# Products of a GRU, attention and expert kernel in two halves of 64 output partitions each

### What does this kernel compute?

```python
def step(h, xs):
    xzt, xrt, xht = xs
    z = jax.nn.sigmoid(xzt + h @ U_z + vz)
    r = jax.nn.sigmoid(xrt + h @ U_r + vr)
    hh = jnp.tanh(xht + r * h @ U + vh)
    h_new = (1.0 - z) * h + z * hh
    return (h_new, h_new)
...
x = x + attn_mean(scan(step, x))                      # causal mean over the positions
y = (shared(x) + top2_of_8_experts(x, cond)) / 3
h = rms(y)
y = y + causal_attention(h @ wq.T, h @ wk.T, h @ wv.T) @ wo.T   # 16 heads, first 32 features zeroed
x = x + y + top2_of_4_experts(rms(y))
```

### What was edited?

Every product is issued as two, each with half of the weight's columns, and each writes half of the output's partitions (0 to 63, 64 to 127). Transposes stay one instruction over the whole array. The products with zeros use 64 columns of weights and write 64 partitions, with the same number of streamed columns. `WHEN`, `FILL`, `FILL_AFTER` and `FILL_LATE` have new values; `FILL` sums to 255,712 columns instead of 262,240, `FILL_AFTER` to 10,976 instead of 10,112.

```diff
     "act.exps": (
-        (147, 149, 149.01, 150, 150.01, 151, 151.01, 152, 152.01, 153, 153.01, 154, 154.01, 155, 155.01, 156,),
...
+        (151, 153, 153.01, 154, 155, 155.01, 156, 157, 157.01, 158, 159, 159.01, 160, 161, 161.01, 162,),
...
-FILL_LATE = 226
+FILL_LATE = 239
...
             def mm(o, w, r, start=True, stop=True):
-                return pe.matmul(o, w, r, start=start, stop=stop, skip_group_check=True)
+
+                n = w.shape[1] // 2
+                pe.matmul(o[0:P // 2], w[:, 0:n], r, start=start, stop=stop, skip_group_check=True)
+                return pe.matmul(o[P // 2:P], w[:, n:], r, start=start, stop=stop, skip_group_check=True)
 
             def transpose(o, x):
                 return pe.transpose(o, x, ident)
 
+            def stream(o, n, start=False):
+                pe.matmul(o, idle[:, 0:P // 2], idle[:, 0:n], start=start, stop=True, skip_group_check=True)
+
             def filler(bk, n):
                 while n > 0:
-                    mm(bk[:, P:P + min(n, 3 * P)], idle[:, 0:P], idle[:, 0:min(n, 3 * P)], start=False)
+                    stream(bk[0:P // 2, P:P + min(n, 3 * P)], min(n, 3 * P))
                     n -= 3 * P
...
             def warm(n):
                 for _ in range(n):
-                    mm(b1[:, 0:3 * P], idle[:, 0:P], idle[:, :])
+                    stream(b1[0:P // 2, 0:3 * P], 3 * P, start=True)
```

More of the change, by code:

```diff
@@ L31 @@
     "act.exps": (
[8 rows of a table removed]
[8 rows of a table added]
     ),
     "act.mixture": (
[L42 to L49, removed]
+        (184, 189, 191, 195, 201, 208,),
+        (258, 261, 263, 265, 269, 272,),
+        (337.01, 339, 341, 342, 345, 348,),
@@ L50 @@
+        (404, 406, 407, 408, 413, 417,),
+        (468, 470, 473, 474, 477, 480,),
+        (533, 534, 535, 536, 537, 538,),
+        (580, 603, 606, 609, 616, 617,),
+        (619, 620, 621, 622, 623, 624,),
     ),
     "act.part1": (
[8 rows of a table removed]
[8 rows of a table added]
     ),
     "act.qkv": (
[L62 to L66, removed]
@@ L67 @@
-        (432, 446, 446.01, 447, 447.01, 448,),
-        (499, 508, 509, 511, 512, 513,),
-        (551, 562, 563, 564, 565, 566,),
+        (108, 121, 121.01, 122, 123, 123.01,),
+        (185, 202, 204, 205, 205.01, 207,),
+        (254, 273, 273.01, 274, 275, 275.01,),
+        (317.01, 334, 335, 335.01, 337, 338,),
+        (378, 391.01, 392, 395, 395.01, 396,),
+        (448, 465, 465.01, 466, 467, 467.01,),
+        (514, 525, 526, 527, 528, 531,),
+        (555, 570, 571, 572, 573, 576,),
@@ L70 @@
     ),
     "act.spreads": (
[8 rows of a table removed]
[8 rows of a table added]
     ),
     "dve.attention": (
[8 rows of a table removed]
[8 rows of a table added]
     ),
     "dve.gate": (
[8 rows of a table removed]
[8 rows of a table added]
     ),
     "dve.mixture": (
[L102 to L109, removed]
+        (197, 198, 199, 213, 214, 216, 218,),
@@ L110 @@
+        (265, 266, 267, 275, 276, 277, 278,),
+        (343, 344, 345, 350, 351, 352, 355,),
+        (409, 410, 411, 419, 420, 421, 422,),
+        (475, 476, 478, 482, 483, 484, 485,),
+        (552, 553, 554, 567, 569, 570, 572,),
+        (615, 616, 617, 625, 626, 627, 628,),
+        (638, 640, 641, 647, 648, 649, 650,),
     ),
     "dve.part1": (
[8 rows of a table removed]
[8 rows of a table added]
     ),
     "dve.prefix": (
[L122 to L129, removed]
+        (64, 65, 66, 67,),
+        (128, 131, 132, 133,),
+        (193, 194, 195, 196,),
+        (257, 258, 259, 260,),
+        (320, 321, 322, 322.01,),
+        (383, 384, 385, 385.01,),
+        (447, 448, 450.01, 451.01,),
+        (511, 513, 516,),
     ),
     "dve.qkv": (
-        (105, 106, 112,),
-        (177, 178, 184,),
-        (233, 234, 240,),
@@ L135 @@
[L135 to L139, removed]
+        (109, 110, 118,),
+        (185, 186, 192,),
+        (255, 256, 262,),
+        (318, 319, 329,),
+        (379, 380, 387,),
+        (449, 450, 460,),
+        (514, 515, 526,),
+        (578, 579, 583,),
     ),
     "dve.router": (
[8 rows of a table removed]
[8 rows of a table added]
     ),
     "dve.setup": (
-        (0, 2, 4, 6, 7, 8, 8.01, 9, 10, 11, 12, 13, 14, 15, 16,),
+        (0, 2, 4, 6, 7, 8, 8.01, 9, 12, 13, 14, 15, 16, 17, 18,),
@@ L153 @@
     ),
     "pe.mixture": (
[13 rows of a table removed]
[13 rows of a table added]
     ),
     "pe.part1": (
[16 rows of a table removed]
[16 rows of a table added]
     ),
     "pe.qkv": (
[L188 to L191, removed]
-        (376,),
-        (446.01,),
-        (509,),
-        (638,),
+        (121,),
+        (201,),
+        (270,),
+        (334,),
+        (392,),
+        (465,),
+        (540,),
+        (637,),
     ),
     "pe.scores": (
[12 rows of a table removed]
[12 rows of a table added]
     ),
     "pe.values": (
[18 rows of a table removed]
[18 rows of a table added]
     ),
@@ L233 @@
         (19, 20, 21, 22,),
-        (29, 30, 31, 32,),
+        (31, 32, 33, 34,),
         (42, 43, 44, 45,),
         (53, 54, 55, 56,),
-        (65, 66, 67, 68,),
+        (66, 67, 68, 69,),
         (77, 78, 79, 80,),
@@ L242 @@
         (2, 3, 4, 6,),
-        (13, 14, 15, 16,),
-        (24, 25, 26, 28,),
+        (13, 14, 15, 17,),
+        (25, 26, 27, 29,),
         (36, 37, 38, 39,),
-        (48, 49, 50, 51,),
-        (60, 61, 62, 63,),
-        (72, 73, 75, 76,),
-        (84, 85, 87, 88,),
+        (48, 49, 50, 52,),
+        (60, 61, 62, 64,),
+        (72, 73, 74, 75,),
+        (84, 85, 86, 88,),
     ),
@@ L252 @@
         (12, 18,),
-        (33, 34,),
+        (24, 30,),
         (41, 46,),
         (57, 58,),
-        (69, 70,),
+        (65, 70,),
         (81, 82,),
@@ L272 @@
         (5,),
-        (17,),
-        (27,),
+        (16,),
+        (28,),
         (40,),
-        (52,),
-        (64,),
-        (74,),
-        (86,),
-    ),
-}
-FILL_AFTER = (0, 768, 0, 0, 0, 0, 0, 0, 0, 0, 0, 0, 0, 0, 0, 0, 0, 0, 0, 0, 0, 0, 0, 0, 928, 0, 0, 0, 0, 928, 0, 0, 0,
+        (51,),
+        (63,),
+        (76,),
+        (87,),
+    ),
+}
+FILL_AFTER = (0, 0, 0, 800, 0, 0, 0, 0, 256, 0, 0, 0, 0, 0, 0, 0, 0, 768, 0, 0, 0, 0, 0, 256, 0, 0, 0, 0, 384, 0, 0,
[4 rows of a table added]
               0, 0, 0, 0, 0, 0, 0, 0, 0, 0, 0, 0, 0, 0, 0, 0, 0, 0, 0, 0, 0, 0, 0, 0, 0, 0, 0, 0, 0, 0, 0, 0, 0, 0, 0,
               0, 0, 0, 0, 0, 0, 0, 0, 0, 0, 0, 0, 0, 0, 0, 0, 0, 0, 0, 0, 0, 0, 0, 0, 0, 0, 0, 0, 0, 0, 0, 0, 0, 0, 0,
[5 rows of a table removed]
-FILL_LATE = 226
[1 row of a table added]
+FILL_LATE = 239
 FILL = {1: 0, 2: 1024, 3: 992, 4: 1024, 5: 992, 6: 1024, 7: 992, 8: 1024, 9: 1024, 10: 1024, 11: 1024, 12: 1024,
```

### What does the profiler show before the change?

The page is one execution under the profiler, slowest core; times in us unless marked ns, Lnnn a source line. Parts: engine busy times, 40 slices in busy tenths (PEclk is TensorE's granted clock), DMA queues, the critical chain, the costliest instruction groups (busy, mean ns, idle before and its releaser), DMA issues.

```text
span 565.2 us, 12850 instructions
## 1 busy us (share of the span) xinstructions
PE 555.5 (98%) x4645; PEld 497.8 (88%) x4645; DVE 306.8 (54%) x1709; ACT 256.9 (45%) x1159; POOL 88.3 (16%) x107
## 2 busy tenths in 40 slices
PE   9999999999999999999999999999999999999996
PEld 7777888788899898998989989999999999898885
DVE  3433555455656565565556655565555665662533
ACT  2233333335444453446444454355444556464551
POOL 3000001500051005100150005100231005106101
PEclk9999999999999999999999999999999999999998
DMA  8000000000000000000000000000000000000000
GB/s 344 11 2 1 2 1 2 2 1 2 1 2 1 6 2 2 0 2 6 2 2 1 7 1 2 1 2 6 1 2 1 2 6 2 1 6 1 1 2 9
DMA packets 2079, 6.32 MB, mean 11 GB/s; under 512 B 224, under 2 KB 1376, under 8 KB 1760
## 3 DMA queue, kind: packets, MB, share of 16 engines
q1 hardware_dynamic: 2016, 5.51, 2.6%
HBM read 4.99 MB, written 0.52 MB: 10 GB/s over the span
## 4 chain that ended last, share of the span: by engine, by line
PE 95%; DMA 2%; DVE 1%; ACT 1%; issue 0%; SPq 0%; POOL 0%; DVEq 0%
PE b L543 35%; PE bk_r L543 27%; PE bk_h L543 18%; PE bk_z L543 11%; PE b L546 4%; DMA ffn_sb<-ffn 2%; ACT p_t L944 0%; POOL rs L1373 0%; DVE ao_m L1223 0%; ACT xn_f L955 0%; DVE nmax L1203 0%; DVE base L1317 0%; ACT gf L959 0%; ACT ge L886 0%; DVE xn L1237 0%
## 5 line engine op out<-in xcount | busy, mean ns | idle before, releaser
L856 ACT ACTIVATE tr<-bk_r 128x4 f32<-128x4 f32 x256 | 44.4, 173 | 145.4 <-PE bk_r L543 144.3
L997 DVE SCALAR_TENSOR_TENSOR g_in<-tr,hist 128x4 f32<-128x4 f32 x256 | 43.2, 169 | 96.8 <-ACT tr L856 94.8
L543 PE MATMUL bk_z<-hist,u_half 128*128 128x4 f32 x510 | 92.9, 253 | 0.0
L543 PE MATMUL bk_r<-kept,u_half 128*128 128x4 f32 x510 | 92.4, 252 | 0.0
L861 ACT ACTIVATE th<-bk_h 128x4 f32<-128x4 f32 x256 | 44.4, 174 | 103.9 <-PE bk_h L543 102.7
L543 PE MATMUL bk_h<-idle 128*128 128x384 bf16 (+6 forms) x460 | 91.4, 302 | 0.0
L543 PEld LDWEIGHTS bk_r<-new,u_half 128*128 128x128 f32 x510 | 77.8, 190 | 14.9 <-DVE new L1004 1.3
L543 PEld LDWEIGHTS bk_h<-g_in,u_half 128*128 128x128 f32 x512 | 77.4, 190 | 15.2 <-DVE g_in L997 1.5
L1004 DVE SCALAR_TENSOR_TENSOR new<-tz,th 128x4 f32<-128x4 f32 x256 | 42.1, 164 | 83.0 <-ACT th L861 80.3
L543 PE MATMUL bk_h<-g_in,u_half 128*128 128x4 f32 x512 | 79.8, 226 | 0.0
L543 PE MATMUL bk_r<-new,u_half 128*128 128x4 f32 x510 | 78.6, 225 | 0.7 <-DVE new L1004 0.7
(11 more groups left out here) (208 smaller groups left out, 879.8 us busy)
## 6 DMA issues: line engine op xcount, KB each, us to landing
ffn_sb<-ffn SPq DMA_DIRECT2D x1, 1986.0 KB, 13.3
mix_sb<-mix SPq DMA_DIRECT2D x1, 1416.0 KB, 9.0
x_sb<-xT SPq DMA_DIRECT2D x1, 512.0 KB, 6.0
out<-fin SPq DMA_DIRECT2D x8, 64.0 KB, 1.5
rec_sb<-rec SPq DMA_DIRECT2D x1, 448.0 KB, 3.6
first_sb<-first SPq DMA_DIRECT2D x1, 272.5 KB, 2.9
cst_sb<-cst SPq DMA_DIRECT2D x1, 234.0 KB, 6.1
```

The source lines that it names most:

```text
L543: return pe.matmul(o, w, r, start=start, stop=stop, skip_group_check=True)
L856: act.activation(tr[:, t % 2, :], at(bk_r, t), ACT.Tanh, scale=0.5).then_inc(R["r_act"], 1)
L997: dve.scalar_tensor_tensor(g_in[:, t % 2, :], tr[:, t % 2, :], 1.0, h_of(t - 1), ALU.add, ALU.mult).then_inc(R["g_ready"], 1)
```

### How fast was the old version?

| | before |
|---|---|
| time, median of 2 runs | 568.54 us (568.5 to 568.58) |
| the profiled execution | 567.0 us, its span 565.2 us |
| TensorE matmul (PE) | 555.5 us busy, 98%, 4645 instructions |
| TensorE weight load (PEld) | 497.8 us busy, 88%, 4645 instructions |
| VectorE (DVE) / ScalarE (ACT) | 306.8 us (54%) / 256.9 us (45%) |
| granted TensorE clock, share of full speed | 0.997 |
| chain that ended last | PE 95% |

### What happened to the run time?

Faster: a run takes 9.6% less time than it did.

| | before | after |
|---|---|---|
| time | 568.54 us | 512.94 us, median of 2 runs (512.33 to 513.55) |
| ratio to before | | 0.9041, 95% interval 0.8986 to 0.9096 |
| span of the profiled execution | 565.2 us | 510.5 us |
| TensorE matmul (PE) | 98%, 4645 instructions | 98%, 8242 instructions |
| weight load (PEld) busy | 497.8 us, 88% | 409.8 us, 80% |

The kernel became 9.6% faster, with 8242 matmuls instead of 4645.

The account below looks back on a forecast made before the run. The prediction took the serial chain of the recurrence as the bound, with TensorE filled throughout. From 568.5 us it took 36 for shorter waits and added 3 after the recurrence: about 535 us, range 500 to 585.

Parts of the forecast that it names:

- The bound: In the recurrence: its serial chain limits the kernel, with 0.48 us between operand and reader, 0.30 us of it weight loads.
- The saving per waiting product: In the recurrence: halves loading side by side save 0.07 us per waiting product, two per step over 255 steps, 36 us.
- the 73 ns: Per pass of a waiting product: the expected load saving, from 190 ns for 128 float32 columns against 117 ns for bfloat16.
- The end: After the recurrence: savings from half-width loads and waits of whole transposes for the array's shape cancel, with 3 us lost.
- The other side: Over all products: halves run one after the other, each load and matmul with fixed cost, 595 us; slower by over 2% 0.22.

### Why was the prediction right, and which terms were off?

**Main cause.** In every step of the recurrence two products wait for an operand, load their weights only then, and are read at once. In two halves, on partitions 0 to 63 and 64 to 127, their loads and matmuls run at the same time on two strips of the array, and each load is half as wide. The shortest wait from operand to reader fell from 0.47 to 0.38 us, twice a step. The 511 waits fell by 59.7 us in sum and the recurrence by 61.2 us. The proof is the run in which both halves of just these two products were put on the same strip (the upper 64 partitions get no share of them there): as many instructions, as narrow, but one after the other. The wait was 0.48 us again and the time 558.7 instead of 512.9 us. The Trainium skill, "TensorEngine Tiling (Array Packing)", section "Key Properties", says that different tiles of the array can load and multiply in parallel; this trace agrees, with halves starting within 0.01 us of each other in a quiet step.

**The bound was named rightly.** The prediction put the limit on the serial chain of the recurrence, not on TensorE's 98% of busy time. TensorE is still 98% busy, and the kernel is 9.6% faster.

**The saving per waiting product was too small.** The prediction took 0.07 us per waiting product, 36 us in all, because it set the width against one pass and called part of it hidden. A load fell from 190 to 135 ns, by 55 ns, less than the 73 ns that it took from comparing float32 with bfloat16 loads; and a bfloat16 load of half the columns hardly fell at all, from 117 to 111 ns. But both passes of a product shrank: the second load now follows the first after 0.05 us instead of 0.11, and the first is shorter too. In a quiet step that is 0.09 us, over 511 waits 46 us. So the right direction came from a comparison that the durations do not bear out, and 0.07 lay near 0.09 partly by luck. The Trainium skill, "TensorE: Matmul & The Clock Gate", section "LDWEIGHTS (loading the stationary operand)", makes load time proportional to columns; the spacing of the loads agrees (0.05 against 0.11 us), their recorded durations do not quite (135 against 190 ns).

**Two terms were missing: the places, and the products that are not waited for.** The other 14 us of the 59.7 are waits that stood above the shortest. The prediction gave the new places no time, and it had no term for the two other products of a step, which also got shorter. With halves everywhere but the places and filler of the kernel before, the kernel took 522.7 us: about 46 of the 55.6 us are the halves and about 10 came with the places. In the last seven tiles of that run the waits above the shortest were 5.6 us less than before in sum, and with the new places another 8.3 us less; so most of this part is the places and the rest the halves. In the first tile of that run TensorE stood still once for 2.7 us and the granted clock then fell to 0.50, which cost some 8 us in its profiled execution; so part of the 10 us may be the clock. Whole products in the new places could not be priced: the clock fell and the time was 699 us.

That the two products that are not waited for also matter is shown by the run that put just these on one strip, one half after the other (again without a share for the upper partitions): it took 546.1 us, 33 more than the changed kernel. In a quiet step of it a matmul of filler ran where `new` was ready, and the product of `new` came behind it. How the 33 us divide between filler and pieces of the tiles stays open: with 256 columns less of filler at each place the granted clock fell to 0.54 in a stretch, and only part of the waits were short again.

**The end came near for another reason.** The forecast was a loss of 3 us behind the recurrence; it is 5.3 us. The reason given was that half-width products save something there and that whole transposes between them cost as much. The first half was wrong: a pass of a 128-column product takes 0.11 us whole or in halves. With halves in the old places, and so the same work at the end as before, this stretch took 84.8 us against 83.2: halves and transposes lost 1.6 us. The other 3.7 us, net of a clock that was 1.00 instead of 0.98, came with the new places, which leave more work for the end, 292 halves of matmuls with `p_t` instead of 268. Around a group of transposes the weight load stands still for 0.20 us ahead and 0.17 us behind. The Trainium skill, "TensorEngine Tiling (Array Packing)", section "Key Properties", says that a change of the array's tiling mode drains TensorE; the gap behind the group fits that, but no run here separates it.

**The other side did not come.** The rival was that the halves run one after the other, each with a fixed cost, for 595 us. They do not; even with the two waiting products forced into that order the time was 558.7 us.

### What carries over to other kernels?

A small product on a latency chain costs its weight loads, and one split over two strips of the array gets them sooner (here 0.20 instead of 0.30 us for both passes), provided that the halves write different partitions and so run side by side. Look for products whose moving operand is short: with 128 float32 columns nothing was gained, and whole transposes among the halves cost a little (1.6 us net at the end). Then fit the places and the filler to the new length of a step: this brought up to 10 us here. Filler that is too long stands in front of the chain, and with 256 columns less at each place, in a kernel with longer products, the clock fell.

### What did the hardware show that was not expected?

- The two halves need not start in the order of the program. With filler on the lower strip, the upper half's first matmul, issued second, started at 101.39 us and the lower's at 101.54; the reader still started after both (101.82).
- A float32 pass of 128 columns takes 0.11 us, one of 224 columns 0.18 us (456.17 to 456.35 in the changed kernel), one of 4 columns 0.05 to 0.06 us, each with both halves side by side. A whole pass was 0.11 us both for 4 columns (in the kernel before, the two loads of a waiting product took 0.30 us together and 0.19 each) and for 128. So with halves the moving columns set the pace of wide products, and splitting helps only where they are few.
- The granted clock can fall although the profile shows TensorE full: with 256 columns less of filler at each place it was 0.99 with 29.93 of 30 us busy, and 0.54 in the next 40 us. What made it fall there is open.
